# Two transformer layers with top-2 experts on one core: users of two shared PSUM banks moved to other slots, projections in fp32, residual and bias added by identity matmuls

### What does this kernel compute?

```python
x = x + attention0(layernorm(x))      # 16 heads of 8; layer 0 fills masked scores with -10000
x = x + experts0(layernorm(x))        # 8 experts, the 2 best per token, 128 -> 256 -> 128, relu
x = x + attention1(layernorm(x))      # as layer 0, but masked scores are -inf
x = x + experts1(layernorm(x))        # silu(x w0) * (x w1), then wo

def attention(x):                     # per sequence
    q, k, v = split(x @ qkv_w + qkv_b)            # per head: 256 x 8
    att = softmax(causal(q @ k.T / sqrt(8)))
    return (att @ v) @ out_w + out_b
```

### What was edited?

The program of each engine in the attention part is ordered anew. The table gives the slots; "next" is the slot of the following step, in which the same sequence counts one more.

| work (bank) | before | after |
|---|---|---|
| statistics, DVE; rstd, POOL; norm, ACT | 0; 1; 2 | 1; 3; 5 |
| turned norm, PE (BA); read by ACT | 4; 5 (and DVE 5) | 8; 9 |
| q, k projections, PE (BA); read by ACT and DVE | 8; 9 | 10; 11 |
| places of the rows, PE (BA); read by DVE | 10; 11 | 7; 8 |
| turned rows of the router, PE (BR); read by ACT | 10; 11 | 0 next; 1 |
| logits, PE (BR); read | 0; DVE 1 | 2; ACT 3 |
| choice of experts, DVE | 3 | 4 |
| last part of the weighted sums, PE; their copy, ACT | 1; 2 | 2; 3 |
| o_norm, POOL (layer 0); turned, PE (BR); read by ACT | 6; 7; 7 | 7; 8; 9 |
| output projection, PE (BR); read | 8; DVE 9 | 10; ACT 11 |
| rows sent, POOL | 0, 3, 6, 9 | 0, 5, 7, 10 |

The norm is no longer split in two halves, and neither are the weights: q, k and v take one fp32 product each. The input and the output bias are multiplied by the identity into the bank of the output projection, and ScalarE copies the sum to X; the two additions on VectorE and GpSimd are gone. GpSimd computes the shifts of both norms in two operations instead of four. The core of the diff:

```diff
 # GpSimd
-                    if b.exists:
-                        for t in range(TILES):
-                            ins = nc.gpsimd.tensor_scalar(x_shift[:, t:t + 1], mv[:, 0, t, 0:1], -1.0, rstd[:, 0, t:t + 1], ALU.mult, ALU.mult)
...
+                    nc.gpsimd.tensor_scalar(below[:, :, :], mv[:, :, :, 0], -1.0, None, ALU.mult)
...
+                    nc.gpsimd.tensor_tensor(shift[:, :, :], below[:, :, :], rstd[:, :, :], ALU.mult).then_inc(S["rstd_ok"], 1)
...
-                    if slot == 2 and b0.exists:
...
-                        nc.gpsimd.tensor_tensor(tiles(b0), tiles(b0), b_out[:, layer, :].unsqueeze(1).broadcast_to([P, TILES, D]),
-                                                ALU.add).then_inc(S["b_ok"], 1)
 # ScalarE
-                nc.scalar.activation(xt_hi[:, b.ring, :], ps[:, BA, 0:SEQ], ACT.Copy).then_inc(S["xt_hi_ok"], 1)
+                nc.scalar.activation(xt[:, b.ring, :], ps[:, BA, 0:SEQ], ACT.Copy).then_inc(S["xt_ok"], 1)
...
+                    if slot == 11 and b4.exists:
+
+                        after(act, S["y_ps"], b4, 1, 1, base)
+                        act.sem_inc(act_passed)
+                        nc.scalar.activation(tiles(b4), ps[:, BR, SEQ:2 * SEQ].rearrange("p (t d) -> p t d", t=TILES), ACT.Copy).then_inc(S["x_ok"], 1)
 # TensorE
-                        for t in range(2):
-                            for j, (a, ww) in enumerate(((xt_hi, w_hi), (xt_lo, w_hi), (xt_hi, w_lo))):
-                                ins = nc.tensor.matmul(ps[:, BA, t * SEQ:(t + 1) * SEQ], ww[:, layer, t, :], a[:, b0.ring, :], start=(j == 0), stop=(j == 2), skip_group_check=True)
...
+                    if slot == 8 and b0.exists:
+                        after(pe, S["v_ok"], b1, 1, 1, base)
+                        after(pe, S["qk_lo_ok"], b1, 1, 1, base)
+                        after(pe, S["m_rep"], b2, 1, 1, base)
+                        after(pe, R["place_ok"], b6, 1, 1, base)
+                        if layer == 0:
+                            after(pe, S["cu_ok"], b3, 1, 1, base)
+                        turn_norm(b0)
...
+                    if slot == 10 and b0.exists:
...
+                        after(pe, S["xt_ok"], b0, 1, 1, base)
+                        for t in range(2):
+                            ins = nc.tensor.matmul(ps[:, BA, t * SEQ:(t + 1) * SEQ], w_qkv[:, layer, t, :], xt[:, b0.ring, :], start=True, stop=True, skip_group_check=True)
+                        ins.then_inc(S["qk_ps"], 1)
+                    if slot == 10 and b4.exists:
...
                         after(pe, S["o_t_ok"], b4, 1, 1, base)
...
+                        rows = ps[:, BR, SEQ:2 * SEQ].rearrange("p (t d) -> p t d", t=TILES)
+                        nc.tensor.matmul(rows, ident[:, :], tiles(b4), start=True, stop=False, skip_group_check=True)
+                        nc.tensor.matmul(rows, ident[:, :], b_out[:, layer, :].unsqueeze(1).broadcast_to([P, TILES, D]), start=False, stop=False, skip_group_check=True)
+                        for t in range(TILES):
+                            ins = nc.tensor.matmul(ps[:, BR, SEQ + t * P:SEQ + (t + 1) * P], o_t[:, t * P:(t + 1) * P], w_out[:, layer, :], start=False, stop=(t == TILES - 1), skip_group_check=True)
+                        ins.then_inc(S["y_ps"], 1)
 # VectorE
-                    nc.vector.tensor_tensor(xt_lo[:, b.ring, :], ps[:, BA, 0:SEQ], xt_hi[:, b.ring, :].bitcast(F32), ALU.subtract).then_inc(S["xt_lo_ok"], 1)
...
-                        nc.vector.tensor_tensor(tiles(b4), tiles(b4), ps[:, BR, SEQ:2 * SEQ].rearrange("p (t d) -> p t d", t=TILES), ALU.add).then_inc(S["x_ok"], 1)
```

More of the change, by code:

```diff
@@ L340, in _ @@
             for layer in range(2):
-                sp.dma_start(w_raw[:, layer, :, :], w["qkv_w"][layer]).then_inc(w_raw_in[layer], 16)
+                sp.dma_start(w_qkv[:, layer, :, :], w["qkv_w"][layer]).then_inc(w_raw_in[layer], 16)
                 sp.dma_start(b_qk[:, layer, :], w["qk_b"][layer]).then_inc(w_attn[layer], 16)
@@ L512, in rstd_of @@
                     after_norms(pool, S["ln_mv"], b, late, layer)
+                    pool.sem_inc(pool_passed)
+                    nc.gpsimd.tensor_scalar(below[:, :, :], mv[:, :, :, 0], -1.0, None, ALU.mult)
                     nc.gpsimd.tensor_tensor(rstd[:, :, :], var_eps[:, :, :], minus_half[:, :, :], ALU.pow).then_inc(S["r_ok"], 1)
-                    if b.exists:
-                        after_norms(pool, S["r_ok"], b, late, layer)
-                        pool.sem_inc(pool_passed)
-                        for t in range(TILES):
-                            ins = nc.gpsimd.tensor_scalar(x_shift[:, t:t + 1], mv[:, 0, t, 0:1], -1.0, rstd[:, 0, t:t + 1], ALU.mult, ALU.mult)
[L519 to L526, removed]
+                    after_norms(pool, S["r_ok"], b, late, layer)
+                    pool.sem_inc(pool_passed)
+                    nc.gpsimd.tensor_tensor(shift[:, :, :], below[:, :, :], rstd[:, :, :], ALU.mult).then_inc(S["rstd_ok"], 1)
                 def row_ids(b):
@@ L564, in attention @@
                     b0, b2, b3, b4, b5, b6, b7 = at(0), at(2), at(3), at(4), at(5), at(6), at(7)
+                    if slot == 3 and (b0.exists or b5.exists):
+                        rstd_of(b0, b5)
+                    if slot == 7 and b4.exists and layer == 0:
+                        after(pool, S["rd_ok"], b4, 1, 1, base)
+                        nc.gpsimd.tensor_tensor(o_norm[:, :, :].rearrange("p t (h r) -> p (t h) r", r=HD), o_sum[:, :, :, :].rearrange("p a g r -> p (a g) r")[:, :, 0:HD],
+                                                o_rden[:, :].unsqueeze(2).broadcast_to([P, TILES * HEADS, HD]), ALU.mult).then_inc(S["o_norm_ok"], 1)
                     if slot % 2 == 1 and b3.exists:
                         select_pair(b3, slot // 2)
-                    if slot == 1 and (b0.exists or b5.exists):
-                        rstd_of(b0, b5)
                     if slot == 8 and b6.exists:
                         row_ids(b6)
-                    if slot % 3 == 0 and b7.exists:
-                        send_row(b7, slot // 3)
-                    if slot == 7 and ahead and ahead.exists:
+                    if slot in (0, 5, 7, 10) and b7.exists:
+                        send_row(b7, (0, 5, 7, 10).index(slot))
+                    if slot == 8 and ahead and ahead.exists:
                         for s in range(PICKS):
@@ L627, in attention @@
                     b0, b1, b2, b3, b4, b5, b6 = (at(i) for i in range(7))
[L628 to L633, removed]
+                    b7 = at(7)
+                    if slot == 1 and b6.exists:
+                        after(act, R["t_ps"], b6, 1, 1, base)
+                        after(act, R["lg_ps"], b7, 1, 1, base)
+                        nc.scalar.activation(rt[:, :], ps[:, BR, 0:SEQ], ACT.Copy).then_inc(R["rt_ok"], 1)
                     if slot % 2 == 0 and b3.exists:
@@ L645, in attention @@
                           .then_inc(S["p_exp"], 1)
[L646 to L652, removed]
+                    if slot == 3 and b4.exists:
+                        after(act, S["pv_ok"], b4, BURSTS, BURSTS, base)
+                        after(act, S["ot_ps"], b5, 1, 1, base)
+                        nc.scalar.activation(o_rows[:, :, :].rearrange("p a t -> p (a t)"), ps[:, BO, :], ACT.Copy)\
+                          .then_inc(S["o_rows_ok"], 1)
+                    if slot == 3 and b6.exists:
+                        after(act, R["lg_ps"], b6, 1, 1, base)
+                        after(act, R["pick_ok"], b7, 1, 1, base)
+                        nc.scalar.activation(lg[:, :, :], ps[:, BR, LG].rearrange("p (t e) -> p t e", t=TILES), ACT.Copy).then_inc(R["lg_ok"], 1)
                     if slot == 3 and b1.exists:
@@ L659, in attention @@
                         ins.then_inc(S["v_ok"], 1)
-                    if slot == 4 and b5.exists:
-                        after(act, R["shift_ok"], b5, 1, 1, base)
+                    if slot == 5 and b0.exists:
+                        after_norms(act, S["rstd_ok"], b0, b5, layer)
+                        after(act, S["t_ps"], b1, 1, 1, base)
+                        act.sem_inc(act_passed)
+                        for t in range(TILES):
+                            ins = nc.scalar.activation(xn[:, t, :], X[:, b0.number * TILES + t, :], ACT.Identity, bias=shift[:, 0, t:t + 1], scale=rstd[:, 0, t:t + 1])
+                        ins.then_inc(S["xn_ok"], 1)
+                    if slot == 6 and b5.exists:
+                        after_norms(act, S["rstd_ok"], b0, b5, layer)
                         past = at(5 + RING)
@@ L667, in attention @@
                             act.wait_ge(rows_sent[b5.ring], TURNS[b5.ring] * 64)
+                        act.sem_inc(act_passed)
                         for t in range(TILES):
```

(130 more changed lines are left out.)

44 lines of the change are left out of this document (12 added, 32 removed).

### What does the profiler show before the change?

The page is one execution under the profiler, slowest core; times in us unless marked ns, Lnnn a source line. Parts: engine busy times, 40 slices in busy tenths (PEclk is TensorE's granted clock), DMA queues, the critical chain, the costliest instruction groups (busy, mean ns, idle before and its releaser), DMA issues.

```text
span 1736.9 us, 50263 instructions
## 1 busy us (share of the span) xinstructions
PE 1378.1 (79%) x14774; PEld 1042.4 (60%) x14775; DVE 1236.5 (71%) x3715; ACT 977.5 (56%) x2051; POOL 1119.4 (64%) x1521
## 2 busy tenths in 40 slices
PE   3888888888888839999488888888888874999980
PEld 2555555555555528888355655555555543999980
DVE  4788888888889645555257988888888865555544
ACT  1566666666666526666336666666666663454540
POOL 3356766767767746777535787777777774666670
PEclk9799999999999859999758999988998985999995
DMA  7122222121212033333222323232332213222219
GB/s 197 58 74 78 75 74 78 67 85 67 85 67 85 24 93 93 96 95 105 64 84 89 102 86 103 80 103 83 99 102 80 83 38 108 81 87 86 87 43 290
DMA packets 154554, 155.19 MB, mean 89 GB/s; under 512 B 19470, under 2 KB 135068, under 8 KB 154464
## 3 DMA queue, kind: packets, MB, share of 16 engines
q1 hardware_dynamic: 135904, 119.12, 22.6%
q0 software_dynamic: 17408, 33.87, 5.9%
q10 hardware_dynamic: 1152, 1.07, 0.2%
HBM read 46.58 MB, written 42.37 MB: 51 GB/s over the span
## 4 chain that ended last, share of the span: by engine, by line
PE 47%; POOL 14%; issue 13%; DVE 11%; ACT 5%; DMA 3%; DVEq 1%; POOLq 1%; ACTq 0%; SPq 0%
PE ps L1011 9%; PE ps L1027 8%; PE ps L817 6%; PE ps L792 6%; PE ps L809 4%; POOL rows_dram L548 4%; POOL rstd L513 4%; PE ps L1019 3%; DVE neg_max L1175 3%; DVE stats L1090 2%; PE ps L947 2%; POOL probs L560 2%; ACT probs L644 2%; PE ps L1034 2%; ACT xn L651 2%
## 5 line engine op out<-in xcount | busy, mean ns | idle before, releaser
L1175 DVE TENSOR_REDUCE neg_max<-ps 128x2 f32<-128x512 f32 (+1 forms) x768 | 502.7, 684 | 127.9 <-PE ps L809 124.1
L644 ACT ACTIVATE probs<-ps 128x1024 f32<-128x1024 f32 x384 | 392.5, 1022 | 186.4 <-PE ps L801 184.9
L560 POOL TENSOR_SCALAR_AFFINE_SELECT probs<-probs 128x512 f32<-128x512 f32 (+1 forms) x384 | 302.8, 789 | 195.5 <-ACT probs L644 192.1
L602 POOL DMA_INDIRECT back_dram<-probs x288 | 282.8, 982 | 161.2 <-issue 117.6
L548 POOL DMA_INDIRECT rows_dram<-x_row,row_at x256 | 261.0, 1020 | 79.4 <-issue 51.3
L792 PE MATMUL ps<-stack 32*128 32x128 f32 (+1 forms) x2048 | 234.1, 329 | 59.1 <-DVE neg_max L1175 37.9
L817 PE MATMUL ps<-probs,v_pad 128*32 128x256 f32 (+1 forms) x4096 | 229.1, 357 | 44.9 <-POOL probs L560 44.6
L792 PEld LDWEIGHTS ps<-stack 32*128 32x128 f32 x2048 | 161.4, 205 | 169.3 <-issue 88.0
L801 PE MATMUL ps<-stack 32*128 32x256 f32 (+1 forms) x2048 | 227.8, 321 | 4.8 <-ACT probs L644 4.8
L809 PE MATMUL ps<-mask_b,ident_b 128*128 128x256 bf16 (+1 forms) x768 | 196.5, 340 | 0.0
L1011 PE MATMUL ps<-up_parts,xt_hi 128*128 x864 | 193.2, 299 | 2.3 <-issue 1.7
(11 more groups left out here) (164 smaller groups left out, 2751.4 us busy)
## 6 DMA issues: line engine op xcount, KB each, us to landing
stack<-halves SPq DMA_DIRECT2D x192, 256.0 KB
probs<-rows_dram SPq DMA_DIRECT2D x144, 130.0 KB
stack<-no_rows SPq DMA_DIRECT2D x64, 128.0 KB
stack<-m_rows SPq DMA_DIRECT2D x64, 128.0 KB, 2.1
y_back<-back_dram SPq DMA_DIRECT2D x64, 128.0 KB, 2.3
probs<-back_dram SPq DMA_DIRECT2D x16, 512.0 KB, 7.0
back_dram<-probs POOLq DMA_INDIRECT x288
rows_dram<-x_row,row_at POOLq DMA_INDIRECT x256
```

The lines of the kernel that those rows point to most:

```text
L560: nc.gpsimd.affine_select(out=view, in_=view, compare_op=ALU.is_ge, fill=0.0, base=0, pattern=[[0, heads], [1, P]], channel_multiplier=-1) ...
L602: nc.gpsimd.indirect_dma_start(out=back_dram, out_offset=bass.IndirectOffsetOnAxis(ap=xs[:, b.six, t, D + 1:D + 2].bitcast(U32), axis=0), ...
L644: nc.scalar.activation(dst, ps[:, BT[0]:BT[0] + 2, :].rearrange("p c (g q) -> p c g q", q=SEQ if kind < 2 else P), ACT.Exp, scale=SCALE)\
L1175: nc.vector.tensor_reduce(neg_max[:, b.ring, 0, min(kind, 1), first:first + n], ps[:, BS[u % 3], :].rearrange("p (c k) -> p c k", c=n), AX ...
```

### How fast was the old version?

| what | before |
|---|---|
| time, median of 3 runs | 1740.43 us |
| the profiled execution: its time, its span | 1738.66 us, 1736.9 us |
| busy PE, DVE, ACT, POOL (share of the span) | 79%, 71%, 56%, 64% |
| chain that ended last: PE, POOL, issue, DVE, ACT | 47%, 14%, 13%, 11%, 5% |
| residual added by VectorE (L1246), mean of one | 406 ns |
| low half of the turned norm, VectorE (L1103), mean of one | 360 ns |
| logits copied by VectorE (L1196), mean of one | 161 ns |
| output bias added by GpSimd (L593), mean of one | 741 ns |
| turned output copied by ScalarE (L692), mean of one | 383 ns |

### Did it help?

Change in run time: +7.6%.

The changed kernel takes 1875.3 us (median of 4 runs, 1866.4 to 1896.8) against 1739.68 us for the kernel before (median of 4 runs): 1.076 times as long, 95% interval 1.069 to 1.084. The forecast was 1,675 us. The run of 1896.8 us lies over 1.5% above the fastest, counts as slow and is left out of the ratio.

The account below looks back on a forecast made before the run. No engine was taken as full; TensorE's waits for shared banks lay on the path. Per step 17.4 - 1.7 + 0.8, less about 0.1, gave 16.4 us; 66 steps give back about 65 us: 1,675 us, between 1,615 and 1,735.

Parts of the forecast that it names:

- a step of 17.4 us: Attention part: one step's length in the chain of waits before the change, 17.37 us, the start of the sum.
- 1.7 of waits: TensorE in attention steps: most of 2.2 us a step of waits for shared banks would go, say 1.7 us.
- 0.8 of products: TensorE in attention steps: new fp32 q, k, v and identity products add 0.8 us a step, some filling remaining waits.
- 0.1 of issue time: Attention steps: about 0.1 us a step less of issue time, taken off the sum.
- The step that failed: Shared banks of TensorE: users two or more slots apart, so most of 2.2 us a step of waits goes, say 1.7.
- the forecast's 3.3: TensorE in attention steps: about 3.3 us a step lost on other engines, 2.2 of it at shared banks.
- all 66 steps: Attention part: 32 steps a layer and some filling, about 66 full ones, together giving back about 65 us.
- the forecast's slower case: New slots make as many waits as the old; 0.8 us of products wholly on the path, 53 us, about 1,793; slower: 0.14.
- The three old waits of layer 0: TensorE waits at shared banks, layer 0: behind c_u 12.6 us in 17 steps, o_norm 11.7, selection of probabilities 13.4.

### Why was the prediction wrong?

**Main cause.** The new slots put two waits of TensorE almost side by side in every step of the attention pipeline. The first is 1.3 us, for m_pad, the padded score maxima that VectorE makes and TensorE turns: VectorE now chooses the experts ahead of them. The second is 0.76 us, for m_rows, ScalarE's copy of the turned maxima: the places of the rows (the matmuls that find where each row goes in the expert lists) now follow the turned maxima at once in the same PSUM bank. Behind the two waits TensorE's granted clock falls from 2.4 to 1.2 GHz, in layer 0 for some 6.5 us of a step of 20.5. Filling just that gap with four products a step that nobody reads took the 1875 us to 1770. Moving the choice behind the maxima, and the places, the turned norm and the router's exponentials later, with nothing computed differently, took them to 1622.

**The accounts of a step.** The forecast added up a step of 17.4 us, less 1.7 of waits, plus 0.8 of products, less 0.1 of issue time, to 16.4. In layer 0 a step grew instead, from 17.64 to 20.49 us: TensorE's busy time from 14.4 to 17.7, while its idle time fell by about 0.5. With the choice and the places moved the same work keeps TensorE busy for 14.65 us at full clock (282.88 of 300 us, steps of 15.54 us). So 3 us of the 17.7 are the clock. The kernel before lost some 0.3 us a step to it as well (a mean of 0.98 between the levels 0.5 and 1 is 4% of the time at half speed, an estimate), so of the growth of 3.3 us about 2.7 are the clock and 0.6 new work. These are sums over pipelined matmuls and so rough, but the filled gap gives the same order: with 1.7 us of products added a step was 2.3 us shorter.

**Layer 1** has some 63 of the 138 us by which the two profiled spans differ, and there the clock explains less of it, since it was low before: 0.91, and 0.89 after. The kernel before could have warned of it: in its layer 1 TensorE waited 0.93, 0.67 and 0.67 us between 1098.1 and 1102.1 us, and the granted clock stood at the lower level from there to 1108.5 us. A step grew from 17.07 to 18.93 us, 1.4 of it busy time and 0.5 idle. By the same estimate about 0.5 us of the busy time is the clock and 0.9 new work; this split was not tested. The two waits are there too (19.3 us for m_pad and 9.4 for m_rows in 15 steps, from 1000 to 1300 us). With the choice and the places moved a step of layer 1 took 15.15 us at full clock, so waits and clock together cost 3.8 us a step there, twice the 1.9 by which it grew.

**The step that failed** is the one that said that the change moves each bank's users two or more slots apart, and so took 1.7 of the 2.2 us a step of waits away, those for c_u (the scaled fill sums), for o_norm (the normed output) and for the selection of probabilities. In layer 0 these three did go: none of them is among the waits after. But a slot is a place in the program order, and not a span of time. The choice of experts, a chain of small operations on VectorE that takes 1.7 us, went from slot 3 to slot 4, where it stands between the last scores and the maxima that TensorE needs next; and the places went to slot 7, one behind the turned maxima of slot 6, in the same bank. The wait for m_pad stood in the list before (6.8 us in 11 of 17 steps) and was not among the three. The waits on other engines were 3.1 us a step before (52.4 us in 17 steps; the forecast's 3.3 counts some issue time with them) and are 2.8 after (39.8 us in 14 steps): 0.3 us went, and not 1.7. I followed the old waits and did not follow VectorE's order through the new slots. The sum also took the waits of layer 0 for all 66 steps; in layer 1 c_u and GpSimd's o_norm do not occur, and from 1000 to 1300 us the largest waits were for score maxima (16.9 us), the selection (12.8) and v_pad, the copied v projection (12.2).

**The clock was held constant.** The sum priced every product by rows at the upper level and had no term for the clock. Before, three waits of 0.7 to 0.8 us in the mean were spread over a step of layer 0 and the clock was 0.98; after, nearly as much waiting in one place gave 0.84. This term was missing, and in layer 0 it is the largest, 2.7 us a step. It also made the forecast's slower case too cheap: that one had new waits in other places, for the places before the turned norm (0.3 us, small) and between the exponentials, and ended at 1,793 us. The Trainium skill, in "TensorE: Matmul & The Clock Gate", section "A second HAM failure mode: psum-queue depth-cycling", describes a kernel that cycles through PSUM banks, in which "the PE micro-idles between MM groups frequently enough that HAM oscillates"; the trace agrees, with 1.00 ahead of the two waits and 0.50 to 0.55 behind them in the same step.

**The products** were priced at 0.8 us a step, 53 us in all, and that was about right: 0.6 us a step in layer 0 by the account above and some 0.9 in layer 1. Alone, in the old slots and with the additions on VectorE and GpSimd gone, they made the kernel 1725 us against 1739, so there they cost less than they relieve. With the new slots but without the two identity products, with the addition back on VectorE and the output bias left out, the kernel took 1859 us, 16 less than 1875. The fp32 products of q and k hold the chain 0.91 us for four records of 256 columns, where 0.88 was forecast. The Trainium skill counts "True FP32: 4 passes through PE array" in "FP8 and Floating Point Precision", section "TensorE Precision Notes"; the trace agrees roughly, with 0.43 us for one such product against 0.12 for one of the old fp32r products of 256 columns (0.71 us for six).

**What was right.** The three old waits of layer 0 went, and the products cost about what was forecast. Once the two new waits are out of the way the change gives 1622 us, below the 1,675 forecast. That does not confirm the sum: part of it is the clock, which is 1.00 there in both layers (200 to 500 and 1000 to 1300 us) and was 0.98 and 0.91 before, and the sum had no such term.

**What stays open.** How much waiting, and how near together, the clock bears was not measured. With the places alone moved later, so that scores stand behind the one wait of 1.3 us, the clock fell in about one step of three and the kernel took 1718 us; the choice alone moved was not run. The filling products multiplied zeros, so they say that the clock stays up when the gap is filled, and not which kind of work is needed.

### What carries over to other kernels?

When users of a shared bank are moved to other slots, write down for each engine the order of its work between the last input and the output that TensorE takes next; a chain of small operations that slips in there is a wait on TensorE, whatever the slot numbers say. Don't put two users of a bank side by side on TensorE if another engine must read between them: put scores or other work of another bank there. Look at the granted clock of single stretches of a step, and if it falls right behind a wait, price that wait by the slower work behind it as well.

### What did the runs show of the hardware?

Two waits of 1.29 and 0.76 us with 0.44 us of transposes between them were followed by some 6.5 us at the lower clock in every step of layer 0, while one wait of 1.29 us with scores behind it was followed by some 3.5 us of it in about one step of three and left the mean at 0.97. Adding 1.7 us of useless products to each step made the kernel 105 us faster. The busy share of TensorE told nothing of its use: it was 79% at 1739 us and 81% at 1875, because matmuls took longer at the lower clock (16 weighted sums 1.86 us where they had taken 1.00).
